# Row maxima of cross-attention scores from the upper 64 rows, two chunks at a time in two row tiles

## What was changed

A chunk contracts over 64 rows instead of 128, the upper parts alone: an even chunk over rows 0 to 63, an odd one over rows 64 to 127, for queries of the first and of the second half. For this the second half of `Q1` holds its upper part in rows 64 to 127 and its lower part in rows 0 to 63, and ScalarE writes the second half of the upper part to `Q2` as well (GpSimd copies only the first half). Chunks are placed in pairs; none stands between the score halves. The first chunk waits for the upper parts alone, the first score half for the lower ones.

```diff
-CHUNK_PLAN = {1: (0, 0, 2), 2: (1, 1, 2), 3: (1, 1, 2), 4: (1, 1, 1), 5: (1, 1, 2), 6: (1, 1, 0), 7: (1, 1, 2), 8: (1, 1, 1), 9: (1, 1, 2), 10: (1, 1, 0)}
+CHUNK_PLAN = {1: (0, 0, 2), 2: (0, 2, 2), 3: (0, 2, 0), 4: (0, 2, 2), 5: (0, 2, 0), 6: (0, 2, 2), 7: (0, 2, 2), 8: (0, 2, 2), 9: (0, 2, 2), 10: (0, 2, 0)}
...
+def chunk_of(c):
+    pair, half = divmod(c, 2)
+    r, k = divmod(pair, 4)
+    return r + 4 * half, k, half
...
-                pool.tensor_copy(Q2[q % 2][0:DC, :], Q1[q % 2][0:DC, :].bitcast(F32)).then_inc(q_copy, 1)
+                pool.tensor_copy(Q2[q % 2][0:DC, 0:QC], Q1[q % 2][0:DC, 0:QC].bitcast(F32)).then_inc(q_copy, 1)
...
-                    evac(Q1[q % 2][0:DC, s * QC:(s + 1) * QC], m_bank("qp", b, q)[s * DC:(s + 1) * DC, :]).then_inc(q_high, 1)
+                    evac(Q1[q % 2][s * DC:(s + 1) * DC, s * QC:(s + 1) * QC], m_bank("qp", b, q)[s * DC:(s + 1) * DC, :]).then_inc(q_high, 1)
+                evac(Q2[q % 2][0:DC, QC:2 * QC], m_bank("qp", b, q)[DC:2 * DC, :]).then_inc(q_high, 1)
...
-                    ins = dve.tensor_tensor(Q1[q % 2][DC:P, s * QC:(s + 1) * QC], m_bank("qp", b, q)[s * DC:(s + 1) * DC, :],
-                                            Q1[q % 2][0:DC, s * QC:(s + 1) * QC].bitcast(F32), ALU.subtract)
+                    ins = dve.tensor_tensor(Q1[q % 2][(1 - s) * DC:(2 - s) * DC, s * QC:(s + 1) * QC], m_bank("qp", b, q)[s * DC:(s + 1) * DC, :],
+                                            Q1[q % 2][s * DC:(s + 1) * DC, s * QC:(s + 1) * QC].bitcast(F32), ALU.subtract)
...
-                r, k = divmod(c, 4)
+                r, k, half = chunk_of(c)
+                rows = slice(half * DC, (half + 1) * DC)
                 if c == 0:
-                    pe.wait_ge(m_out[M_BANK["qp", b, q]], M_NTH["qp", b, q])
+                    pe.wait_ge(q_high, at(q_high, b, 3 * q + 2))
...
-                pe.matmul(m_bank("mx", b, q, c)[:, 0:CH], Q1[q % 2][:, r * P:(r + 1) * P], K1[bp][:, CH_AT[k]:CH_AT[k] + CH],
+                pe.matmul(m_bank("mx", b, q, c)[:, 0:CH], Q1[q % 2][rows, r * P:(r + 1) * P], K1[bp][rows, CH_AT[k]:CH_AT[k] + CH],
                           start=True, stop=True).then_inc(m_full[M_BANK["mx", b, q, c]], 1)
...
                 if t == 0 and s == 0:
+                    pe.wait_ge(m_out[M_BANK["qp", b, q]], M_NTH["qp", b, q])
                     pe.wait_ge(q_copy, at(q_copy, b, q + 1))
```

More of the change, by code:

```diff
@@ L360, in decoder @@
         k_high = sem("k_high", 4)
-        q_high, q_copy = sem("q_high", 2 * NQ), sem("q_copy", NQ)
+        q_high, q_copy = sem("q_high", 3 * NQ), sem("q_copy", NQ)
         m_full = [sem(f"m_full{bank}") for bank in range(M_BANKS)]
@@ L610, in q_copy_high @@
             def q_copy_high(b, q):
-                pool.wait_ge(q_high, at(q_high, b, 2 * q + 2))
+                pool.wait_ge(q_high, at(q_high, b, 3 * q + 1))
                 pool.wait_ge(sc_full[1], at(sc_full[1], b, (q - 1) * NK))
-                pool.tensor_copy(Q2[q % 2][0:DC, :], Q1[q % 2][0:DC, :].bitcast(F32)).then_inc(q_copy, 1)
+                pool.tensor_copy(Q2[q % 2][0:DC, 0:QC], Q1[q % 2][0:DC, 0:QC].bitcast(F32)).then_inc(q_copy, 1)
             def normalise(b, q):
@@ L1074, in q_lows @@
                 for s in range(2):
-                    dve.wait_ge(q_high, at(q_high, b, 2 * q + s + 1))
-                    ins = dve.tensor_tensor(Q1[q % 2][DC:P, s * QC:(s + 1) * QC], m_bank("qp", b, q)[s * DC:(s + 1) * DC, :],
-                                            Q1[q % 2][0:DC, s * QC:(s + 1) * QC].bitcast(F32), ALU.subtract)
+                    dve.wait_ge(q_high, at(q_high, b, 3 * q + 1 + 2 * s))
+                    ins = dve.tensor_tensor(Q1[q % 2][(1 - s) * DC:(2 - s) * DC, s * QC:(s + 1) * QC], m_bank("qp", b, q)[s * DC:(s + 1) * DC, :],
+                                            Q1[q % 2][s * DC:(s + 1) * DC, s * QC:(s + 1) * QC].bitcast(F32), ALU.subtract)
                 ins.then_inc(m_out[M_BANK["qp", b, q]], 1)
@@ L1083, in chunk_max @@
                     dve.wait_ge(nm_done, at(nm_done, b, q - 1))
-                dve.tensor_reduce(pmax[q % 2][:, c // 4, c % 4:c % 4 + 1], m_bank("mx", b, q, c)[:, 0:CH], AX.X, ALU.max).then_inc(m_out[M_BANK["mx", b, q, c]], 1)
+                r, k, _ = chunk_of(c)
+                dve.tensor_reduce(pmax[q % 2][:, r, k:k + 1], m_bank("mx", b, q, c)[:, 0:CH], AX.X, ALU.max).then_inc(m_out[M_BANK["mx", b, q, c]], 1)
             def neg_max(b, q):
```

## The computation

```python
kv_rope = kv_c * cos[None] + _rotate_half(kv_c) * sin[None]
q_r = jnp.einsum('bshq,hqr->bhsr', q_big, W_qr)
k_r = jnp.einsum('bld,hdr->bhlr', kv_rope, W_kr)
scores = jnp.einsum('bhsr,bhlr->bhsl', q_r, k_r)
attn = jax.nn.softmax(scores, axis=-1)
ctx_c = jnp.einsum('bhsl,bld->bhsd', attn, kv_rope)
```

## Where the time went without the edit

| | us |
|---|---|
| time, median of 3 | 1725.33 |
| profiled execution: its time / its span | 1726.93 / 1724.9 |
| TensorE (PE) busy | 1611.8 (93%) |
| VectorE (DVE) busy | 997.1 (58%) |
| ScalarE (ACT) busy | 888.3 (51%) |
| GpSimd (POOL) busy | 1056.9 (61%) |
| TensorE's share of the chain that ended last | 68%, and 17% "issue" |

### One profiled run, no edit

One profiled execution on the slowest core, in us unless ns is written; L12 is line 12 of the kernel. 1 busy time (PEld: TensorE's weight loads), 2 busy tenths in 40 slices (PEclk: granted clock), 3 DMA queues, 4 the chain that ended last, 5 costly groups with the idle time before them and its releaser, 6 DMA issues.

```text
span 1724.9 us, 23862 instructions
## 1 busy us (share of the span) xinstructions
PE 1611.8 (93%) x7930; PEld 980.4 (57%) x7930; DVE 997.1 (58%) x1887; ACT 888.3 (51%) x1994; POOL 1056.9 (61%) x939
## 2 busy tenths in 40 slices
PE   5988999999999999999999999999999999998994
PEld 3555665565655666566655666566655666564542
DVE  5214465656567565756567565756567565756643
ACT  2551455555555455555555455555555555543452
POOL 2120686668665776668666776668666776656550
PEclk8996999999999999999999999999999999998996
DMA  7220000000000000000000000000000000000000
GB/s 178 83 59 1 0 8 23 8 7 7 2 23 14 7 8 23 7 13 5 3 23 14 7 7 23 7 14 7 1 23 13 7 8 7 7 13 7 7 14 12
DMA packets 59478, 30.15 MB, mean 17 GB/s; under 512 B 39645, under 2 KB 55005, under 8 KB 59357
## 3 DMA queue, kind: packets, MB, share of 16 engines
q1 hardware_dynamic: 59356, 28.63, 6.3%
HBM read 26.12 MB, written 2.23 MB: 16 GB/s over the span
## 4 chain that ended last, share of the span: by engine, by line
PE 68%; issue 17%; ACT 6%; POOL 4%; DVE 3%; DMA 1%; SPq 0%; ACTq 0%; POOLq 0%; DVEq 0%
PE p_pv L1392 17%; PE p_mx L1365 9%; PE p_sc L1382 9%; PE p_sc L1383 8%; PE p_side L1205 6%; PE p_side L1306 3%; POOL acc L639 3%; PE p_mx L1354 2%; ACT ps L723 2%; PE p_side L1214 2%; PE p_side L1243 2%; PE p_side L1274 1%; ACT probs L858 1%; PE p_side L1223 1%; PE p_mx L1401 1%
## 5 line engine op out<-in xcount | busy, mean ns | idle before, releaser
L639 POOL TENSOR_TENSOR acc<-acc,probs 128x512 f32<-128x512 f32 x512 | 648.0, 1294 | 142.5 <-ACT probs L858 142.4
L1084 DVE TENSOR_REDUCE pmax<-p_mx 128x1 f32<-128x402 f32 x1024 | 544.3, 570 | 321.9 <-PE p_mx L1365 311.5
L858 ACT ACTIVATE probs<-p_sc 128x512 f32<-128x512 f32 (+1 forms) x832 | 469.3, 597 | 426.3 <-PE p_sc L1383 425.2
L1392 PE MATMUL p_pv<-probs,kv 128*64 128x512 f32 (+1 forms) x1664 | 409.5, 610 | 0.0
L1382 PE MATMUL p_sc<-Q,K 128*128 128x512 f32 (+1 forms) x832 | 372.3, 447 | 3.7 <-ACT probs L858 2.4
L1365 PE MATMUL p_mx<-K,Q 128*128 128x402 f32 x1024 | 338.7, 375 | 22.9 <-DVE pmax L1084 17.1
L1383 PE MATMUL p_sc<-Q,K 128*128 128x512 f32 (+1 forms) x832 | 329.2, 396 | 0.0
L1365 PEld LDWEIGHTS p_mx<-K,Q 128*128 128x128 f32 x1024 | 183.3, 191 | 197.6 <-issue 124.4
L1392 PEld LDWEIGHTS p_pv<-probs,kv 128*64 128x64 f32 (+1 forms) x1664 | 100.1, 136 | 184.4 <-issue 135.0
L608 POOL TENSOR_TENSOR ps<-ps,s_inv 128x512 f32<-128x512 f32 x96 | 119.9, 1249 | 138.6 <-DVE s_inv L974 138.6
L1382 PEld LDWEIGHTS p_sc<-Q,K 128*128 128x128 f32 (+1 forms) x832 | 154.2, 185 | 73.8 <-ACT probs L858 23.2
(11 more groups left out here) (205 smaller groups left out, 1697.6 us busy)
## 6 DMA issues: line engine op xcount, KB each, us to landing
sums<-r_dram SPq DMA_DIRECT2D x64, 128.0 KB, 2.8
kv_in<-in_ctx_dram SPq DMA_DIRECT2D x8, 384.0 KB
x_in<-in_x_dram SPq DMA_DIRECT2D x8, 256.0 KB, 3.5
out_dram<-xn SPq DMA_DIRECT2D x8, 256.0 KB, 2.2
qm<-in_L_ffn_w_gate_dram SPq DMA_DIRECT2D x2, 512.0 KB, 4.6
probs<-in_L_xattn_Wq_dram SPq DMA_DIRECT2D x8, 128.0 KB, 2.2
probs<-in_L_xattn_Wo_dram SPq DMA_DIRECT2D x8, 128.0 KB, 2.4
ctxT<-in_L_xattn_Wq_dram SPq DMA_DIRECT2D x8, 128.0 KB, 2.2
```

Source lines behind the costliest of these rows:

```text
L639: pool.tensor_tensor(a[:, cs], a[:, cs], probs[:, slot(b, q, t), cs], ALU.add).then_inc(add_pool[s], 1)
L858: act.activation(probs[0:m, slot(b, q, t), s * QC:(s + 1) * QC], p_sc[0:m, s, :], ACT.Exp).then_inc(p_ready[s], 1)
L1084: dve.tensor_reduce(pmax[q % 2][:, c // 4, c % 4:c % 4 + 1], m_bank("mx", b, q, c)[:, 0:CH], AX.X, ALU.max).then_inc(m_out[M_BANK["mx", b, ...
L1392: ins = pe.matmul(p_pv[s * DC:(s + 1) * DC, :], kv[bp][0:m, t, 0:DC], probs[0:m, slot(b, q, t), s * QC:(s + 1) * QC], start=t == 0, stop=t ...
```

## Expected

The prediction took TensorE, busy 93% of the span, to bound the kernel where the change acts. Its terms summed as 1725 - 80 + 60 + 65 - 10, about 1760 us, range 1695 to 1805.

## Timing with the edit

The edit cost 3.8% of the run time.

The changed kernel takes 1790.42 us (median of 4 runs, 1789.37 to 1791.69) against 1726.49 us before, measured with it: a ratio of 1.0375, 95% interval 1.0363 to 1.0387. It is 64 us slower.

The account below looks back on a forecast made before the run.

Parts of the forecast that it names:

- The largest gain of the sum: On TensorE, the two chunks of a pair running side by side: 80 us less over 512 pairs.
- its largest loss: In steps 4, 6 and 8, two pairs back to back on three banks make the fourth chunk wait: about 65 us.
- 20 were to be gained: Row tiles on TensorE: 80 us less from pairs side by side, about 60 us back for changes of tiling.
- 55 were forecast: The new plan's waits for banks: about 65 us lost, less some 10 us of old chunk waits.
- A pair run side by side needs some 0.22 us, 80 us less in all.: On TensorE, 1,024 chunks at 0.19 us take about 195 us; 512 pairs would take about 113 us.
- About 0.1 us a change of tiling.: On TensorE, 18 more changes of tiling in a block, some 570 in all, cost about 60 us.
- Back-to-back pairs wait for banks, about 65 us, less 10 of old waits.: In steps 4, 6 and 8, the fourth chunk waits for its bank, counted 0.7 us, 93 times; old chunk waits may go.
- The third evacuation, ScalarE's write of the upper part to `Q2`, lies off the path.: On ScalarE, about half busy, the added evacuation was claimed to lie off the path; the sum gives it no term.

## Looking back

### Why the prediction was right in direction and wrong in its terms

The forecast was 1760 us, 1695 to 1805, slower; it came out at 1790.42 against 1726.49. TensorE was rightly named as the bound. The largest gain of the sum does not exist, and its largest loss is smaller than it was put: in row tiles 27 us were lost where 20 were to be gained, and the plan cost 27 us in the full array where 55 were forecast. Two errors of opposite sign brought the number near, and that is luck.

- *A pair run side by side needs some 0.22 us, 80 us less in all.* This step failed. The chunks of a pair do run together: with both in one row tile a pair took 0.57 us, in two tiles 0.38. But 0.38 is not 0.22. The 0.19 us of a chunk before was the distance at which the next matmul of the same shape followed; a row-tiled pair is followed by another shape, unless a second pair stands behind it, and that shape started 0.38 us after the pair. From a score half over two chunks to the contexts it is 0.32 + 0.38 = 0.70 us in row tiles and 0.23 + 0.46 = 0.69 in the full array. The Trainium skill, page "TensorEngine Tiling (Array Packing)", section Key Properties, says: "Changing tiling mode (not just tile) drains the TensorE". The trace is in line with it: a lone row-tiled chunk takes the same 0.37 to 0.38 us to leave as a pair, where a full-array chunk before another matmul of its shape took 0.19.
- *About 0.1 us a change of tiling.* Right per change: 0.09 into a pair, 0.11 at the matmul behind it (0.34 instead of 0.23). But gain and changes together were forecast at -20 us and are +27.2: with the chunks alone put back on the full array the kernel took 1763.21 us. That run also starts its first chunks later, which costs 9.5 us in a full-array kernel with the old plan, so the row tiles alone may cost more than 27: where that wait stood, at the first pair of each block, the 31 places took 38.7 us in row tiles without it, and 31.1 in the kernel before, where it was short.
- *Back-to-back pairs wait for banks, about 65 us, less 10 of old waits.* The mechanism is right: three times a block three chunks are followed by a fourth that starts 1.12 us after the first (median), and waits of TensorE for maxima rose from 17.1 to 54.4 us. The size was too large: under the full array the new plan costs 27.2 us (1736.01 to 1763.21), with waits for maxima 25.0 us longer, and taking away two of three such places gave 28.7 us in row tiles and 12.3 in the full array. What remains of the plan's cost in the full array, 14.9 us with one place left, has 9.9 us more of these waits than the old plan and was not split further.
- *The third evacuation, ScalarE's write of the upper part to `Q2`, lies off the path.* It holds for the changed kernel as far as its waits tell. It holds only because the first chunk no longer waits for the lower parts: with that wait and the full array, the new layout alone took 1736.01 us, 9.5 more than before.

The main cause of the 64 us: two pairs of chunks meet at three banks, 94 times in the kernel. Even with full-array chunks the plan that does this costs 27.2 us more than the old one, with 25.0 us more of waits for maxima. Row tiles then add 27.2 us instead of bringing a gain, and by the traces of the two kernels they add it at the same places: all 94 together, from the score half before the four chunks to the second matmul behind them, took 31 us longer than with full-array chunks. In the median it is 0.09 us more into the first chunk, 0.10 more until the fourth, which runs alone, and 0.09 more until the next matmul. A pair that stands by itself beside contexts breaks even: side by side saves about 0.09 us, and the change of shape that it adds costs 0.09 to 0.11. With 62 of the 94 places taken away the row-tiled kernel gave back 28.7 us; the 35 us that it still lost to the kernel before were not split further. Pairing could not be left out: row-tiled chunks at the old places took 1877.08 us. The two shares and the 9.5 us add up to the 64 along this path of runs; on another path they differ, as the shares interact: with one of three meeting places left row tiles cost 10.8 us over the full array (1761.75 and 1750.91).

### What to carry to other kernels

Here a matmul of 402 columns in a stream of its own shape moved TensorE on by 0.19 us; cut to half the array among other shapes it took 0.38, alone or in a pair. Whether many row-tiled pairs in a row would gain, no run here shows. Before packing small matmuls into tiles, count the changes of shape per packed group and price them from a place in the trace where the shape changes already. And when a faster producer comes in bursts, count the buffers between it and its consumer: three banks took three chunks, and the fourth came at the pace of the 0.53 us maxima, alone and without its partner.

### What was not expected of the hardware

One row-tiled chunk and two in two row tiles take the same 0.38 us on TensorE until another shape starts; a second chunk in the same row tile adds 0.19, as in the full array. And the first matmul of the full array behind a row-tiled one takes 0.34 us to its successor instead of 0.23, so the way out of a shape costs about as much as the way in.
